# A two-layer transformer kernel on 8 cores in another order on all five engines, with another bank table and a split product

## The chip, the cores and the metric

One Trainium2 chip, 8 cores, each with its own share of the input (2 of 16 sequences) and no exchange between them. The metric is the device time of the slowest core in microseconds. Each core has TensorE (PE), VectorE (DVE), ScalarE (ACT), GpSimd (POOL) and SyncE (SP), the last used for DMA issues only.

## The reference

```python
x = L0_attn_x                                    # (16, 512, 256) f32
x = x + layernorm(attn(layernorm(x)))            # 16 heads of 16, 4 key/value heads, causal
x = x + layernorm(ffn(layernorm(x)))
# attn: q, k, v = x Wq^T, x Wk^T, x Wv^T; softmax(q k^T / 4 + causal) v; then Wo^T
# ffn:  x weight^T + (x summed over 4 slices of 64) @ disha   -> one 256x256 product
```

## The kernel before

A core has 2 sequences of 4 tiles of 128 tokens. The work is cut in two ways. Four *parts* of 256 tokens are normalised (ln1), turned (transpose_x), projected to q and k/v, split into a rounded high and a low rest (high_q, low_q, high_k, low_k) and stacked by DMAs of SyncE into QS and KS, where 64 rows hold three products high x high, low x high, high x low of one head group. The two halves of the partitions (rows 0 to 63 and 64 to 127) hold different heads, so score matmuls use 64 rows in one half or the other. The rest of QS must be zero (zero_q) and of KS minus one (ones_k).

Eight *units* are the query tiles, in the order (sequence, tile) = (0,0) (0,1) (0,2) (0,3) (1,3) (1,2) (1,1) (1,0). For each unit:
- **max** (PE, L585 to 601, 88 steps): scores of 128 queries against all their keys, one to four heads in one PSUM bank: 16 heads of 128 columns for units 0 and 7, 256 for 1 and 6, 384 for 2 and 5, 512 for 3 and 4. VectorE reduces them to the masked row maximum (max_reduce, L902).
- **split_max** (POOL, L1095, L1097), **turn_m** (PE, L607), **copy_mT** (ACT, L766), **stack_m** (SP, L416): the maxima go back into QS as one more row, so that the scores come out with the maximum already taken off.
- **s** (PE, L616, 80 tiles of 64 x 512), **Exp** into PT (ACT, L772), the causal **mask** for diagonal tiles (POOL, L1102), **pv** (PE, L632, 20 steps of 8 matmuls).
- **copy_o** (ACT, L778), **turn_o** (PE, L641), **norm_o** (DVE: reciprocal L911, product L913), **turn_o_normed** (PE, L649), **copy_oT** (L782), **out_project** (PE, L659), ln2 by squares on ACT (L791) and a power on POOL (L1033), the residual (POOL L1107 for the first three units, DVE L919 for the rest), **turn_x2** (PE, L667), **copy_x2T**, **ffn** (PE, L677), ln3 and ln4 the same way (ACT L791; POOL L1063, L1070, L1033), finish (POOL L1112 or DVE L938) and store (SP, L425).

The weights are prepared on VectorE ahead of the first reduction: sum_wf (L976), wf_rows and wo_rows (L943 to 951); wf_means (PE, L581) and wf_columns (DVE, L957) follow later.

The order of everything is written out by hand. Each engine walks through a main sequence (PE: score tiles 0 to 79; ACT: their Exp; DVE: reductions 0 to 87; POOL: the 32 masks; SP: none), and a table per engine (PE_AT and so on) places every other step behind a member of it: place 302 is behind tile 3, after what is placed at 300 and 301; negative places come ahead of tile 0. Steps with the same place run in a fixed sequence of kinds. BANKS gives, in TensorE's order, which of 8 PSUM banks each piece of work takes; bank_free makes TensorE wait for the last reader of the work that had the bank before.

## Time and profile before

| | |
|---|---|
| median of 3 runs | 105.13 us (104.85 to 115.45) |
| span of the profiled execution, slowest core | 103.3 us (all cores 103.0 to 103.3) |
| PE busy | 94.5 us, 91% |
| DVE busy | 77.9 us, 75% |
| ACT busy | 77.1 us, 75% |
| POOL busy | 63.2 us, 61% |

The busy shares are means over stages with different limits. In forty slices the page shows PE at 9 tenths or more from the fifth microsecond on, DVE full up to about 57 us, ACT from about 44 to 87 us. Ends of matmuls are modelled, so a busy PE can hide short waits.

### The profile page before, as it was taken

To read this page: it belongs to the slowest core of one execution; us is meant where nothing else is said; L and a number is where in the kernel's file an instruction comes from. 1 tells how busy PE (TensorE), PEld (TensorE's weight loads), DVE (VectorE), ACT (ScalarE), POOL (GpSimd) and SP (SyncE) were. 2 spreads that over 40 slices of the span, in tenths; PEclk is the share of its full clock that TensorE was granted. 3 is DMA by queue.
4 is the path that set the end of the run, shared out by engine and by line. 5 is a ranking of instruction groups with operands and counts; after the bars stand their busy time and mean duration, and the time that the engine had idled before them with its cause. 6 is when DMAs were issued, how large, how long until landed. Compare 5 with 4: busy or idle time off the path is not lost.

```text
span 103.3 us, 2221 instructions; the slowest of 8 cores (103.0 to 103.3 us)
## 1 busy us (share of the span) xinstructions
PE 94.5 (91%) x595; PEld 55.7 (54%) x595; DVE 77.9 (75%) x328; ACT 77.1 (75%) x186; POOL 63.2 (61%) x133
## 2 busy tenths in 40 slices
PE   4989698997999999999999899999999999999910
PEld 1338477973745735663457433644453646688800
DVE  3367999999799999999998668987982220458571
ACT  3952435262958859999899899999998999688810
POOL 7765989992678379435883217510741849268870
PEclk9999999999999999999999999999999999999995
DMA  2978466343154800200000000000000110000232
GB/s 52 296 188 253 113 190 217 100 128 79 25 202 125 294 6 3 102 6 6 0 0 0 4 9 0 3 0 6 0 10 6 57 51 0 0 0 13 69 127 102
DMA packets 8219, 7.34 MB, mean 71 GB/s; under 512 B 784, under 2 KB 7952, under 8 KB 8208
## 3 DMA queue, kind: packets, MB, share of 16 engines
q1 hardware_dynamic: 7920, 6.95, 22.2%
q10 hardware_dynamic: 288, 0.26, 0.8%
q8 instruction: 5, 0.08, 0.4%
q14 instruction: 6, 0.05, 0.3%
HBM read 2.10 MB, written 1.05 MB: 30 GB/s over the span
## 4 chain that ended last, share of the span: by engine, by line
PE 61%; DMA 10%; ACT 8%; SPq 6%; issue 5%; POOL 3%; DVE 2%; POOLq 1%; ACTq 0%
PE ps_bank L632 16%; PE ps_bank L616 11%; PE ps_bank L598 9%; DMA dish_sb<-dish 6%; PE ps_bank L659 6%; PE ps_bank L677 4%; ACT PT L772 4%; ACT ln_squares L791 4%; PE ps_bank L641 4%; SPq L359 3%; DMA QS<-q_split 2%; DMA KS<-k_split 2%; PE ps_bank L649 2%; POOL ln_rstd L1033 2%; PE ps_bank L551 2%
## 5 line engine op out<-in xcount | busy, mean ns | idle before, releaser
L902 DVE CUSTOM_DVE_ANT_0 masked_scores<-ps_bank,causal 128x128 bf16<-128x128 f32 (+3 forms) x128 | 54.0, 486 | 4.3 <-PE ps_bank L598 4.2
L772 ACT ACTIVATE PT<-ps_bank 128x512 f32<-128x512 f32 x80 | 42.2, 606 | 2.2 <-PE ps_bank L616 1.7
L1102 POOL TENSOR_SCALAR_AFFINE_SELECT PT<-PT 128x512 f32<-128x512 f32 x32 | 19.6, 634 | 12.7 <-ACT PT L772 12.6
L598 PE MATMUL ps_bank<-KS,QS 64*128 64x128 f32 (+3 forms) x128 | 22.3, 353 | 1.0 <-DMA KS<-k_split 0.7
L616 PE MATMUL ps_bank<-QS,KS 64*128 64x512 f32 x80 | 20.8, 434 | 0.0
L632 PE MATMUL ps_bank<-PT,V 128*32 128x512 f32 x160 | 20.3, 601 | 0.1
L598 PEld LDWEIGHTS ps_bank<-KS,QS 64*128 64x128 f32 x128 | 13.3, 185 | 8.9 <-DVE m_raw L902 3.3
L616 PEld LDWEIGHTS ps_bank<-QS,KS 64*128 64x128 f32 x80 | 10.5, 184 | 6.0 <-DVE m_raw L902 1.9
L1033 POOL TENSOR_TENSOR ln_rstd<-ln_veps,powexp 128x1 f32<-128x1 f32 (+1 forms) x20 | 11.8, 590 | 1.7 <-POOL ln_veps L1039 0.2
L902 DVE DVE_READ_ACCUMULATOR2_ANT m_raw<- 128x1 f32 x128 | 10.6, 82 | 0.0
L911 DVE RECIPROCAL rz<-ps_bank 128x16 f32<-128x16 f32 x8 | 2.0, 255 | 9.5 <-PE ps_bank L641 9.5
L659 PE MATMUL ps_bank<-wo_sb,oT 128*128 128x256 f32 x32 | 8.6, 395 | 0.0
L677 PE MATMUL ps_bank<-wfsum,x2T 128*128 128x256 f32 x32 | 8.1, 385 | 0.0
L632 PEld LDWEIGHTS ps_bank<-PT,V 128*32 128x32 f32 x160 | 3.9, 108 | 7.2 <-issue 4.1
L572 PE MATMUL ps_bank<-xT,wqkv_sb 128*128 128x256 f32 x32 | 7.7, 382 | 0.0
L1095 POOL CAST msplit<-m_raw 128x16 fp32r<-128x16 f32 x8 | 1.6, 196 | 10.0 <-DVE m_raw L902 9.9
L791 ACT ACTIVATE ln_squares<-ps_bank,zero 128x256 bf16<-128x256 f32 x14 | 6.6, 468 | 1.1 <-PE ps_bank L677 0.6
L659 PEld LDWEIGHTS ps_bank<-wo_sb,oT 128*128 128x128 f32 x32 | 5.5, 189 | 3.0 <-ACT oT L782 1.1
L572 PEld LDWEIGHTS ps_bank<-xT,wqkv_sb 128*128 128x128 f32 x32 | 5.9, 190 | 0.9
L457 PE MATMUL ps_bank<-warm 128*128 128x512 bf16 x12 | 4.8, 581 | 1.4 <-POOL warm L1009 1.4
L677 PEld LDWEIGHTS ps_bank<-wfsum,x2T 128*128 128x128 f32 x32 | 5.5, 190 | 0.9 <-ACT x2T L787 0.2
L778 ACT COPY oT_raw<-ps_bank 128x512 f32<-128x512 f32 x8 | 4.7, 593 | 1.7 <-PE ps_bank L632 1.6
(84 smaller groups left out, 129.1 us busy)
## 6 DMA issues: line engine op xcount, KB each, us to landing
QS<-q_split SPq DMA_DIRECT2D x9, 256.0 KB, 2.6
block_out<-xhat SPq DMA_DIRECT2D x8, 128.0 KB, 1.9
x_sb<-x SPq DMA_DIRECT2D x7, 128.0 KB, 5.0
KS<-k_split SPq DMA_DIRECT2D x12, 64.0 KB, 2.1
QS<-q_split SPq DMA_DIRECT2D x6, 128.0 KB, 2.2
wout_sb<-wout SPq DMA_DIRECT2D x1, 512.0 KB, 5.9
wqkv_sb<-wqkv SPq DMA_DIRECT2D x1, 256.0 KB, 3.3
x_sb<-x ACTq DMA_DIRECT2D x1, 128.0 KB, 2.9
```

Source lines behind the costliest of these rows:

```text
L457: nc.tensor.matmul(bank(step, n)[:], warm[:, 0:P], warm[:], start=True, stop=True)
L572: last = nc.tensor.matmul(bank("project_q", j)[:, PW * i:PW * (i + 1)], wq_sb[:, c, P * i:P * (i + 1)], xT[:, j % SLOTS, c, :], start=(c = ...
L598: last = nc.tensor.matmul(bank("max", n)[:, w * i:w * (i + 1)], QS[row:row + TILE, b, s, P * qt:P * (qt + 1)], KS[row:row + TILE, b, s % T ...
L616: nc.tensor.matmul(bank("s", s)[:].rearrange("p (h q) -> p h q", h=HG), KS[row:row + TILE, b, i, P * kt:P * (kt + 1)], QS[row:row + TILE, ...
L632: last = nc.tensor.matmul(bank("pv", u)[32 * g:32 * (g + 1), :], V1[:, LOAD_AT.index((b, kt)), g, :], PT[:, (s + i) % RING, :], start=(kt ...
L659: last = nc.tensor.matmul(bank("out_project", u)[:, 0:D], oT[:, u % KEEP, c, :], wo_sb[:, c, :], start=(c == 0), stop=(c == NC - 1), skip_ ...
L677: last = nc.tensor.matmul(bank("ffn", u)[:, 0:D], x2T[:, u % KEEP, c, :], wf_sb[:, c, :], start=(c == 0), stop=(c == NC - 1), skip_group_c ...
L772: nc.scalar.activation(PT[:, s % RING, :], bank("s", s)[:], ACT.Exp).then_inc(exp_done, 1)
L791: nc.scalar.activation(ln.squares[:, u % KEEP, :], values, ACT.Square, bias=bias, accum_out=ln.square_sum[:, u:u + 1]).then_inc(ln.square_ ...
L902: nc.vector.tensor_tensor_reduce(out=masked_scores[:, done % 3, 0:w], in0=bank("max", n)[:, w * i:w * (i + 1)], in1=causal[:, S - w:S], sc ...
L1033: nc.gpsimd.tensor_tensor(ln.rstd[:, a:a + k], ln.veps[:, a:a + k], powexp[:, 0:k], ALU.pow).then_inc(ln.rstd_done, 1)
L1102: nc.gpsimd.affine_select(out=v, in_=v, compare_op=ALU.is_ge, fill=0.0, base=0, pattern=[[0, HG], [1, P]], channel_multiplier=-1).then_inc ...
```

## The change

The engines keep their work; what is new is:
- All five order tables, and BANKS. Each step has a place of its own now, so that no two depend on the sequence of kinds.
- A max step of a unit with several heads in a bank (units 0, 1, 6, 7) now does two banks at once, and its matmuls alternate between the row halves, head by head. For one head per bank a step is one bank, as before.
- norm_o: the reciprocal (invert_z) is a step of its own, and the product of 128x256 is two instructions of 128x128 into a permuted o_sb; the rows of Wo are permuted to match on the host.
- QS is zeroed by tile and not by head: tiles 1 to 3 on ACT, 0 on DVE, 4 to 7 on POOL (1024 elements a partition each, eight in all as before), and a part waits only for its own two. Part 0's queries are stacked in 3 DMAs of 256 KB, not 6 of 128 KB.
- 11 + 2 filler matmuls at the start, not 12 + 3; one Copy of one column on ACT ahead of the rest; the wait for constants is split in two.
- oT_raw, rz and o_sb have 2 buffers, not 4. Many functions for variants (turn_blocks and others) are there and placed nowhere.

The places that the steps of the prediction use, before and after:

```diff
 PE, around unit 2's maxima and the column means
-... ffn.. max 12, 13, s0, s1, max 14, wf_means, turn_v 1, turn_m 1, max 15 ...
+... project_q 3, s0, max 12, 13, 14, s1, turn_v 2, wf_means, turn_m 1, max 15 ...
 PE, last score tiles and the end
-... s73, pv 16, turn_o 4, ffn 2, turn_o 5, s74 to s79, pv 17, pv 18, out_project 3,
-turn_o_normed 4, 5, turn_o 6, pv 19, out_project 4, turn_o 7, turn_o_normed 6, out_project 5 ...
+... s73, turn_o 4, ffn 2, pv 16, s74 to s79, pv 17, pv 18, turn_o 5, turn_o_normed 4,
+out_project 3, turn_o 6, pv 19, turn_o_normed 5, out_project 4, turn_o 7, turn_x2 3 ...
 DVE
-stats 0, apply 0-1, stats 1, 2, 3, low_k 0, apply 2-3, sum_wf, low_q 0, wf_rows, wo_rows,
-red 0 to 13, wf_columns, red 14 ...; end: ... finish 4, 5, ln4_var 7, finish 6, 7
+stats 0, zero_q 0, apply 0-1, stats 1, 2, apply 2-3, low_k 0, stats 3, sum_wf, low_q 0,
+wf_rows, wo_rows, red 0 to 14, wf_columns, red 15 ...; end: ... finish 4, ln4_var 7, finish 5, 6, 7
 ACT
-... exp 23, ln2_scale 1, scale_f 0, exp 24, 25, 26, ln3_squares 1, copy_o 2 ...
+... exp 23, ln2_scale 1, scale_f 0, ln3_squares 1, exp 24, 25, copy_o 2 ...
-... exp 33, scale_f 1, copy_mT 4, exp 34 ...; exp 54, ln3_squares 2, exp 55 ...
+... exp 34, copy_mT 4, scale_f 1, exp 35 ...; exp 54, exp 55 ...
-copy_o 6, ln2_squares 3, copy_oT 4, 5, copy_o 7, ln3_squares 3 ...
+copy_o 6, ln2_squares 3, ln3_squares 2, copy_oT 4, copy_o 7, ln3_squares 3, copy_oT 5 ...
 POOL
-... mask 15, ln2_rstd 1, slack 0, ln4_rstd 0 ...; finish_out 0, ln4_rstd 1, split_max 4 ...
+... mask 15, slack 0, ln2_rstd 1, ln4_rstd 0 ...; slack 1, mask 27, ln4_rstd 1, split_m 4 ...
 SP
-high_k 0, low_k 0, high_q 0, low_q 0 (halves), high_q 1, low_q 1, low_k 1, high_k 1, stack_m 0 ...
+high_k 0, low_k 0, high_q 0, low_q 0, high_q 1, low_q 1, high_k 1, stack_m 0, low_k 1 ...
```

The new functions that change instructions:

```diff
 def max_tile(n):
+    items = MAX_STEPS[n]              # two banks where a bank holds several heads
+    for item in items:
+        bank_free("max", item)
...
-    for i in range(k):
-        last = nc.tensor.matmul(bank("max", n)[:, w * i:w * (i + 1)], ...)
-    last.then_inc(max_in_psum, 1)
+    for k in range(heads):
+        for item in items:
+            _, r, s, _ = MAX_ITEMS[item]
+            last = nc.tensor.matmul(bank("max", item)[:, w * k:w * (k + 1)],
+                                    QS[TILE * r:TILE * (r + 1), b, s + k, tokens],
+                                    KS[TILE * r:TILE * (r + 1), b, (s + k) % TG, 0:w], ...)
+            if k == heads - 1:
+                last.then_inc(max_in_psum, 1)

 def norm_o(u):
-    nc.vector.tensor_tensor(o_sb[:, u % KEEP, :].rearrange("p (g h d) -> p h g d", g=KVH, h=HG),
-                            turned[:, :, :, 0:DH], rz_u.unsqueeze(3).broadcast_to([P, HG, KVH, DH]),
-                            ALU.mult).then_inc(o_normed, 1)
+    for c in range(NC):
+        last = nc.vector.tensor_tensor(o_sb[:, n % 2, c].rearrange("p (g k d) -> p k g d", g=KVH, d=DH),
+                                       turned[:, c, :, :, 0:DH],
+                                       rz_u[:, c].unsqueeze(3).broadcast_to([P, HG // NC, KVH, DH]),
+                                       ALU.mult)
+    last.then_inc(o_normed, 1)
```

## Rows read from the trace of the kernel before

**Rows 1.** The slowest core: span and mean granted clock of TensorE.

```profile
core 0: 103.3 us, clock 0.989
```

**Rows 2.** Busy time by stage: PE, PEld, DVE, ACT, POOL, clock, DMA.

```profile
16.20:26.40 10.20, 9.20 (x57) 7.03 (x56) 10.10 (x69) 4.37 (x11) 7.72 (x13) 1.00 0.42 126
26.40:57.40 31.00, 30.63 (x186) 17.05 (x184) 29.85 (x102) 26.85 (x66) 20.79 (x41) 1.00 0.19 62
57.40:86.40 29.00, 28.84 (x223) 14.00 (x224) 18.26 (x100) 27.42 (x62) 12.23 (x26) 1.00 0.04 13
86.40:98.70 12.30, 12.25 (x72) 9.36 (x70) 6.75 (x18) 10.14 (x37) 8.43 (x24) 1.00 0.07 23
98.70:103.30 4.60, 0.00 (x0) 0.00 (x0) 1.94 (x6) 0.00 (x0) 1.54 (x4) 0.76 0.33 114
```

**Rows 3.** The chain of waits from 55 to 57.5 us.

```profile
55.28 0.15 ACT ln_squares L791
...
56.28 0.55 POOL ln_rstd L1033
...
57.43 0.30 PE ps_bank L607
```

**Rows 4.** The chain of waits at the end.

```profile
96.65 1.45 ACT ln_squares L791 x5
...
100.54 0.48 DVE xhat L938
```

**Rows 5.** The chain of waits at the start: start us, us, what.

```profile
5.16 6.20 DMA dish_sb<-dish
...
11.39 0.91 DVE wfsum L976
```

**Rows 6.** DMA issues of the query stacks: count, KB, median us to landing.

```profile
QS<-q_split SPq DMA_DIRECT2D x9, 256.0 KB, 2.6
...
QS<-q_split SPq DMA_DIRECT2D x6, 128.0 KB, 2.2
```

**Rows 7.** Timeline of VectorE: start us, us, instruction, [idle before <-releaser].

```profile
16.41 0.28 DVE L902 CUSTOM_DVE_ANT_0 masked_scores<-ps_bank,causal 128x128 bf16<-128x128 f32 x1
16.62 0.28 DVE L902 CUSTOM_DVE_ANT_0 masked_scores<-ps_bank,causal 128x128 bf16<-128x128 f32 x1
...
26.94 0.69 DVE L957 TENSOR_TENSOR wfsum<-wfrow,ps_bank 128x512 f32<-128x512 f32 x1 [0.55 <-PE ps_bank L581]
...
58.45 0.56 DVE L902 CUSTOM_DVE_ANT_0 masked_scores<-ps_bank,causal 128x384 bf16<-128x384 f32 x1 [0.96 <-PE ps_bank L598]
```

**Rows 8.** Groups of instructions by form: busy us, mean ns.

```profile
L902 DVE CUSTOM_DVE_ANT_0 masked_scores<-ps_bank,causal 128x256 bf16<-128x256 f32 x32 | 11.3, 420 | 0.9 <-PE ps_bank L598 0.9
...
L902 DVE CUSTOM_DVE_ANT_0 masked_scores<-ps_bank,causal 128x128 bf16<-128x128 f32 x32 | 7.1, 284 | 0.4 <-PE ps_bank L598 0.4
L913 DVE TENSOR_TENSOR o_sb<-ps_bank,rz 128x256 f32<-128x256 f32 x8 | 3.4, 425 | 0.3
```

**Rows 9.** Timelines of ScalarE and GpSimd.

```profile
49.58 0.56 ACT L803 ACTIVATE osum<-ps_bank,zero,ln_rstd 128x256 f32<-128x256 f32 x1 [0.72 <-POOL ln_rstd L1033]
...
71.16 0.53 ACT L791 ACTIVATE ln_squares<-tsum,neg_mean 128x256 bf16<-128x256 f32 x1
...
49.51 0.74 POOL L1107 TENSOR_TENSOR tsum<-y_norm,x_sb 128x256 f32<-128x256 f32 x1
```

**Rows 10.** The chain of waits on TensorE: scores and maxima.

```profile
60.95 0.47 PE ps_bank L616 x4
...
70.90 0.68 PE ps_bank L598 x8
...
75.84 0.50 PE ps_bank L598 x8
```

**Rows 11.** Who waited for whom: us in total, times, longest us.

```profile
PEld ps_bank L598 <- DVE m_raw L902: 3.3, 8, 0.8
```

**Rows 12.** Timeline of VectorE at the end.

```profile
99.91 1.11 DVE L938 SCALAR_TENSOR_TENSOR xhat<-ps_bank,ln_rstd,tsum 128x256 f32<-128x256 f32 x2
```

More of the change, by code:

```diff
@@ L55 @@
+    "scale_f": {0: 2302, 1: 3402},
 }
 DVE_AT = {
[L57 to L66 removed]
@@ L67 @@
-    "copy_oT": dict(enumerate([8702], 7)),
-    "ln2_var": dict(enumerate([8703], 7)),
-    "ln2_apply": dict(enumerate([8700, 8701, 8702, 8704, 8704], 3)),
-    "copy_x2T": dict(enumerate([8705], 7)),
-    "ln4_var": dict(enumerate([8706], 7)),
-    "finish_last": dict(enumerate([8703, 8704, 8705, 8705, 8706, 8706], 2)),
+    "zero_q": {0: -998},
+    "ln1_stats": {0: -999, 1: -995, 2: -994, 3: -990},
+    "ln1_apply": {0: -997, 1: -996, 2: -993, 3: -992},
+    "low_q": {0: -988},
+    "low_k": {0: -991},
@@ new lines @@
+    "sum_wf": {0: -989},
+    "wo_rows": {0: -986},
+    "wf_rows": {0: -987},
+    "wf_columns": {0: 1401},
+    "invert_z": {0: 2501, 1: 3701, 2: 5501, 3: 7501, 4: 8701, 5: 8703, 6: 8704, 7: 8708},
+    "norm_o": {0: 2601, 1: 3801, 2: 5502, 3: 7701, 4: 8702, 5: 8705, 6: 8706, 7: 8709},
+    "copy_oT": {7: 8711},
+    "ln2_var": {7: 8713},
+    "ln2_apply": {3: 8707, 4: 8710, 5: 8712, 6: 8715, 7: 8716},
+    "copy_x2T": {7: 8717},
+    "ln4_var": {7: 8720},
+    "finish_out": {2: 8714, 3: 8718, 4: 8719, 5: 8721, 6: 8722, 7: 8723},
@@ L113, in sandwich_kernel @@
+WOUT_BEHIND = 8
+EPS_BY_DVE = []
+SQUARES = {"ln2_var": "ln2_squares", "ln4_var": "ln4_squares"}
 def sandwich_kernel(nc, x, wqkv, wout, dish2, out):
@@ L453, in _, with keep_clock @@
         def _(pe):
-            def keep_clock(step, n):
-                for _ in range(KEEP_AT.get(step, {}).get(n, 0)):
-                    nc.tensor.matmul(bank(step, n)[:], warm[:, 0:P], warm[:], start=True, stop=True)
-            def keep_clock_early(n):
+            def keep_clock(to, n):
                 for _ in range(n):
-                    nc.tensor.matmul(spare_bank[:], warm[:, 0:P], warm[:], start=True, stop=True)
+                    nc.tensor.matmul(to[:], warm[:, 0:P], warm[:], start=True, stop=True)
             def bank_free(step, n):
@@ L687, in _ @@
                 for u in at(PE_AT, "turn_m", place):
-                    transpose_m(u)
+                    turn_m(u)
+                for u in at(PE_AT, "turn_o", place):
+                    turn_o(u)
+                for u in at(PE_AT, "turn_o_normed", place):
+                    turn_o_normed(u)
                 for i in at(PE_AT, "pv", place):
@@ L808, in _ @@
             act.wait_ge(zero_ready, 1)
-            for i in range(ZERO_STEPS - 1):
-                zero_q(i)
+            nc.scalar.copy(first[:], zero[:]).then_inc(first_done, 1)
             for place in places(ACT_AT, len(TILES)):
```

902 lines of the change are left out of this document (531 added, 371 removed), and 19 rows, old and new, of tables (ACT_AT, PE_AT).

## The prediction

> **What bounds the kernel now.** I read the cores first: all spans lie within 0.3 us (the table above), and the granted clock of the slowest was 0.989 of full speed, its upper level [rows 1]. So one core can be followed, and no disturbed die is in it. The profiled execution took 103.3 us, the median run 105.13 us; 1.83 us lie around the span, and I carry them over unchanged.
>
> Then the busy time by stage [rows 2]. From 16.2 to 57.4 us VectorE is full (10.10 of 10.20, then 29.85 of 31.0): it reduces the masked maxima of the 8 units, and a unit's scores can't be made before its maxima are reduced, split, turned, copied and stacked by a DMA. From 57.4 to 98.7 us TensorE is full (28.84 of 29.0, 12.25 of 12.3), with ScalarE close behind up to 86.4 us (27.42 of 29.0). The last 4.6 us hold no matmul. A busy TensorE is a modelled one, so I took the chain of waits too: from turn_m(4) at 57.43 us [rows 3] it runs through TensorE alone, until it leaves it for ScalarE's squares at 96.65 us [rows 4]. The reader is to see three limits, one after the other: a change in order can save only what the limiting engine of the stage waits for, or what makes its own work shorter.
>
> **The start, up to 16.2 us.** VectorE's first maximum comes after sum_wf, which starts at 11.39 us, within 0.03 us of the last weight transfer's landing (5.16 + 6.20) [rows 5]; low_q(0) stands behind it, and both row centrings too. In the new order the same four steps stand behind the same transfer, in the same sequence. What is moved ahead of it (zero_q(0), apply of tiles 2 and 3, low_k(0), stats(3)) lay before 11.39 us already, with waits for x between. On SyncE the three halved issues of part 0 fall away: it was six issues of 128 KB and becomes three of 256 KB, at 2.6 against 2.2 us to landing [rows 6]. Unit 0's queries are there some 0.4 us later, at about 15.6 us (sum_wf's end at 12.3, some 0.7 for low_q and its issue, 2.6 to landing), which is still ahead of 16.2 us where VectorE gets to them. Cost 0, gain 0: VectorE's wait for the weights covers it. If that cover were gone, 0.4 us.
>
> The first scores get better placed: stack_m(0) no longer stands behind low_k(1) and high_k(1) on SyncE, and s0 no longer behind max 12, which waited for keys. I read about 1.2 us off the first Exp. Nothing comes of it by itself, as unit 1's scores hang on VectorE.
>
> **VectorE's stage, 16.2 to 57.4 us.** Its visible holes are 0.55 us ahead of wf_columns [rows 7] and small ones. wf_columns waited for the column means, which TensorE could make only once the stacked keys of part 1 had let max 12 go. Now a third reduction stands ahead of wf_columns, and wf_means comes 3 steps further on in TensorE's order, but the keys of part 1 are needed no earlier. I take the hole as closed: gain 0.55.
>
> Against it stands the normalising product in two instructions. No row shows half a product. A 128x256 product takes 425 ns [rows 8]. The nearest rows for a halving are the reductions: 284 ns for 128 columns, 420 for 256 [rows 8], and back to back they start 0.21 us apart at 128 columns [rows 7], which is 0.07 less than one lasts. Two halves by duration: 2 x (425 - 136) = 578, that is 153 ns more; by distance of starts, 153 - 70 = 83 ns more. The lower bound is nothing (same elements), the upper 153 ns. I take 0.08 us, as the two halves have no wait between them. Three lie in this stage: 0.24 lost. The other five are in TensorE's stage, where VectorE is idle for a third of the time [rows 2]: 0 (if VectorE were late there, 0.08 each). Net gain on VectorE: 0.31 us.
>
> Whether it reaches the end of the stage is another matter. At 57.43 us TensorE's turn_m(4) was released by POOL, whose split waited for ln4_rstd(1), which waited for ScalarE's ln4_squares(1) at 55.28 us [rows 3]; that order is kept. VectorE's last reduction of unit 4 had ended shortly before, so both lines arrive together. On ScalarE's line one thing changes. ln3_squares(1) stood behind three Exp; now it comes right behind scale_f(0) and waits for POOL's residual. scale_f(0) began at 49.58, POOL's residual at 49.51 for 0.74 us [rows 9]: ScalarE will stand some 0.2 us, then run the square it ran later before. Queued behind it are exp 24 and all that follows, on which TensorE's banks hang. Slack(0) now runs ahead of ln2_rstd(1) on POOL, which gives back 0.2 us. So I carry the 0.31 us to turn_m(4), rounded to 0.3.
>
> **TensorE's stage, 57.4 to 98.7 us.** The work is the same. Two things can shorten it. Two 64-row matmuls in different row halves run side by side: four scores took 0.47 us, or 0.23 per pair of 512 columns [rows 10]. Before, eight maxima of 256 columns ran as two in the upper half, two in the lower, and took 0.68 us; eight of 128 columns took 0.50 us [rows 10]. The change alternates the halves head by head. By the pair's rate eight of 256 would be 4 x 0.115 = 0.46 and eight of 128 would be 0.23: 2 x 0.22 + 2 x 0.27 = 1.0 us for units 6 and 7. That is the upper bound, the lower is 0. But 0.50 us for eight of 128 is 0.0625 us for each, though only half of them had a neighbour in their own half: what paces these is most likely the weight load that each one needs, and alternating doesn't remove it. I take 0.2 us, near the lower end, for the first matmuls of 256 alone.
>
> Here a rule can be weighed against the row. The Trainium skill, "TensorE: Matmul & The Clock Gate", section "Part 3: Packing small matmuls", says that matmuls in different row groups start about 4 ns apart and their weight loads overlap too. By it the alternation would be worth the full 1.0 us and the time would be 103.9 us; by the row of eight 128-column maxima it is worth a fifth of that.
>
> The second is where work moves. ln3_squares(2), 0.53 us of ScalarE and a read of its sum [rows 9], leaves the Exp stream and goes to the end, between ln2_squares(3) and copy_oT(4). While TensorE bounds, that gives nothing, and at the end it makes copy_oT(4) and what is queued behind it 0.6 us later; but ScalarE was idle for 2.2 of those 12.3 us (10.14 busy) [rows 2], and out_project(4) now has turn_o(5), turn_o(6) and a pv step ahead of it. Sum 0. turn_o(5) moves from between the score tiles to behind pv 18: the same 0.4 us on the same engine, 0.
>
> **The bank table.** TensorE waits for the last reader of a bank. Counted from unit 2 on up to the last maxima, 5 steps of the old table take a bank whose last work lies at most 4 steps back, and 16 of the new one. In the old kernel such waits on weight loads came 8 times from VectorE, 3.3 us, 0.41 each [rows 11]. Of the new short ones I followed the steps ahead of each: nearly all have a pv step (1.0 us) or a transpose group between writer and next writer, in which the reader gets done. Taken as 0; upper bound below.
>
> **The end, behind 98.7 us.** finish(5) now stands behind ln4_var(7) on VectorE, and its store behind it on SyncE. Before, finish(6) began at 99.91 us [rows 12] and finish(7) at 100.54 us [rows 4], so VectorE has 0.15 us of air between them and needs 0.48 for one more finish; and one more store is issued ahead of the last. It costs between 0 (if finish(5) runs while the last rstd is made) and 0.48 us. I take 0.1.
>
> **Sum.** 103.3 - 0.3 (VectorE's hole less the split products) - 0.2 (alternation) + 0.1 (end) = 102.9 us of span; with 1.83 us around it 104.7 us.
>
> **The rivals.**
> - *All of it arrives.* The hole (0.55), the 0.96 us hole at 58.45 [rows 7], which would close if turn_m(4) came earlier, the full 1.0 us of alternation, and nothing lost: 2.5 us, 102.6 us. For it: every hole had a cause in the order. Against it: the spacing of the 128-column maxima, and POOL's power for ln4 at 56.28 [rows 3], which still stands ahead of the split of unit 4.
> - *The alternation runs at the pair's full rate* and the rest as forecast: 0.8 us more than taken, 103.9 us. For it: score pairs do run at 0.23 us [rows 10]. Against it: the eight maxima at 0.50.
> - *The short bank turns decide; slower.* If 6 of the 11 additional short turns wait 0.41 us each, that is 2.5 us, 107.6 us with the gains lost. It decides from the point on where the reader of a bank lags by more than the one pv step in between, the likeliest place being s58 and s59, which take the banks of s55 and s56, with ScalarE two to three tiles behind TensorE. For it: ScalarE is 27.42 of 29.0 busy there. Against it: the pv step in between.
> - *The tail stalls.* ln3_squares(2) ahead of copy_oT(4) makes TensorE wait in the chain oT, out_project, rstd, x2T, each link late by up to 0.6 us, twice: 1.2 us, 106.0 us.
> - *The change does nothing*, every limit stays where it is: 105.1 us.
>
> **How the numbers follow.** What a measurement of this kernel can tell from no change is about 2%, 2.1 us. Chances: the forecast with its neighbourhood, the unchanged case included (103.8 to 105.5 us), 0.46; alternation at full rate 0.08; tail 0.08; all arrives 0.20, spread over 102.2 to 103.2 us, so that 0.17 lie below 103.0; bank turns 0.18, spread over 106.3 us (three waits, no gain) to 109, so that 0.12 lie above 107.2. That makes faster 0.17, within 2% 0.71, slower 0.12. The range 102.6 to 107.2 us leaves out 0.08 of the first rival and 0.12 of the last.
>
> **What the new profile would show.** Step by step: sum_wf again right behind its transfer, the first reduction near 16.2 us; no hole at wf_columns; the product in 2 x about 0.28 us; turn_m(4) at about 57.1 us; eight maxima of 128 columns still near 0.5 us and not 0.25; TensorE full from there, the last matmul near 98.3 us; 4.6 to 4.7 us behind it. I am wrong if TensorE's chain shows waits for ScalarE or VectorE between 57 and 86 us (banks), if the turn of unit 4 comes late on POOL, if the first reduction isn't near 16.2 us, or if the last stretch behind the matmuls is over 5 us.

## The result: 3.3% slower

The kernel after takes 108.47 us (median of four executions, 108.29 to 109.14) beside 105.09 us (three executions, 104.85 to 105.13) for the kernel before: a ratio of 1.0334 with a 95% interval of 1.030 to 1.037. In some executions of every kernel the cores of one die or of both run at a granted clock near 0.83; such executions are left out of all times below, and such cores out of all comparisons of cores. The view of the cores of after (span and mean granted clock):

```profile
core 0: 104.3 us, clock 0.997
core 1: 104.8 us, clock 0.986
core 2: 106.4 us, clock 0.984
core 3: 104.4 us, clock 0.990
...
die 1 (median of its cores): 104.7 us, clock 0.988
```

Before, all cores lay within 0.3 us. Now seven lie between 104.3 and 105.2 us, and one stands 1.7 us above their middle. It isn't always the same one, nor always one alone: in the second execution it was core 3 with 106.7 us, in the fourth cores 4 and 6 with 106.3 and 107.1. So there are two losses to find, one that all cores have and one that a single core has. The busy time by stage of core 0, an ordinary core, with the columns of [rows 2]:

```profile
16.20:26.40 10.20, 10.20 (x72) 7.90 (x71) 10.19 (x69) 5.27 (x14) 5.96 (x12) 1.00 0.33 100
26.40:57.40 31.00, 30.73 (x186) 17.33 (x184) 30.27 (x108) 26.63 (x65) 22.01 (x43) 1.00 0.22 66
57.40:86.40 29.00, 28.84 (x224) 13.77 (x224) 17.89 (x99) 27.33 (x59) 11.90 (x25) 1.00 0.03 8
86.40:98.70 12.30, 12.10 (x70) 9.13 (x68) 6.62 (x21) 10.39 (x38) 8.75 (x24) 1.00 0.08 27
98.70:104.30 5.60, 0.00 (x0) 0.00 (x0) 2.04 (x6) 0.00 (x0) 1.69 (x5) 0.95 0.33 108
```

The middle is near what was forecast: VectorE busy 30.27 of 31.0 where it had 29.85 [rows 2]. What is new stands at both ends. The table has the starts of the steps read from the timelines, as medians over the eight cores; "behind" is from the end of the last matmul to the end of the span.

| | first reduction | from it to turn_m(4) | to pv 19 | to the last matmul's end | behind it |
|---|---|---|---|---|---|
| before | 16.14 | 41.11 | 30.11 | 11.11 | 4.65 |
| after | 16.94 | 40.35 | 30.00 | 11.44 | 5.86 |
| difference | +0.8 | -0.76 | -0.1 | +0.3 | +1.2 |

That is 1.5 us on an ordinary core. The slowest core adds another 1.5 us (it stands 1.7 us above the median core, where it stood 0.2 us above it before), and 0.2 us more lie around the span (2.05 instead of 1.83). Together that is 3.2 of the 3.3 us measured; the rest is rounding and the difference between medians of stages and of sums.

**The head, core 0.** The timeline of VectorE and GpSimd (start, duration, engine, line, operation; in brackets the idle time ahead and what ended it):

```profile
5.55 0.95 POOL L1201 MEMSET QS<- 128x1024 f32 x1
5.63 1.33 DVE L948 TENSOR_SCALAR xhat<-x_sb,ln_mv,ln_rstd 128x256 f32<-128x256 f32 x2 [0.18 <-POOL ln_rstd L1205]
...
15.33 1.41 DVE L1099 TENSOR_SCALAR wo_sb<-wout_sb,w_mv 128x256 f32<-128x256 f32 x2
15.39 0.95 POOL L1171 MEMSET KS<- 128x1024 f32 x1
16.66 1.28 POOL L1257 TENSOR_TENSOR q_split<-q_whole,q_split 128x512 fp32r<-128x512 f32 x1 [0.32 <-ACT q_whole L795]
16.75 0.29 DVE L979 CUSTOM_DVE_ANT_0 masked_scores<-ps_bank,causal 128x128 bf16<-128x128 f32 x1
```

Twice a memset of GpSimd runs beside a pair of VectorE's tensor_scalar, and twice the pair takes 0.6 us longer or more: 1.33 us where the same pair took 0.74 before, 1.41 where it took 0.62 to 0.81 on the cores of the kernel before. The first is zero_q(4). The old zero_q(0) had a `pool.wait_ge(xhat_dve, 2)` in front of it that held it until the applies were done; the diff removes it. The second is ones_k(1), which stood far behind.

**The head, core 2.** TensorE's timeline of core 0, and then of core 2, whose start is the same up to 0.5 us:

```profile
6.79 0.67 PE L561 MATMUL ps_bank<-identf,xhat 128*128 128x128 f32 x4 [1.22 <-DVE xhat L948]
```
```profile
3.48 2.77 PE L481 MATMUL ps_bank<-warm 128*128 128x512 bf16 x6
7.28 1.09 PE L561 MATMUL ps_bank<-identf,xhat 128*128 128x128 f32 x4 [1.03 <-DVE xhat L948]
8.16 1.06 PE L481 MATMUL ps_bank<-warm 128*128 128x512 bf16 x2
9.13 1.90 PE L574 MATMUL ps_bank<-xT,wqkv_sb 128*128 128x256 f32 x4
```

Four transposes take 1.09 us instead of 0.67, and four projections of keys and values 1.90 us, where core 0 needed 1.10: core 2 is at the lower of TensorE's two levels (1.2 GHz) there, and its clock records show the upper one only from 10.7 us on. It had stood idle for 1.03 us, between the last filler and the late transpose. The idle time alone doesn't tell the cores apart: core 0 stood idle for 1.22 us, cores 5 and 6 for 1.5. Their clock records show the upper level from 4.7 to 4.9 us on, while their fillers still ran. Cores 1 and 3 ran all 11 fillers without it, as core 2 did, but had it at 6.3 and 6.7 us; why core 2 alone had it only at 10.7 isn't shown. Its first maximum comes at 17.68 us (core 0: 15.97), and these 1.7 us it carries to the end.

**The end, core 0.** VectorE and GpSimd again, the last matmul having ended at 98.53 us:

```profile
98.28 0.55 POOL L1205 TENSOR_TENSOR ln_rstd<-ln_veps,powexp 128x1 f32<-128x1 f32 x1
98.91 0.19 POOL L1243 TENSOR_SCALAR slack<-ln_square_sum 128x1 f32<-128x1 f32 x1
99.14 0.43 DVE L1071 BATCH_NORM_STATS2 ln_stats<-ps_bank 128x6 f32<-128x256 f32 x1 [1.06 <-POOL slack L1243]
99.55 1.18 POOL L1205 TENSOR_TENSOR ln_rstd<-ln_veps,powexp 128x1 f32<-128x1 f32 x2
99.95 1.29 DVE L1086 SCALAR_TENSOR_TENSOR xhat<-ps_bank,ln_rstd,tsum 128x256 f32<-128x256 f32 x3
```

ln4_var(7) waits 1.06 us, not for its matmul but for slack4(7), a column of 128 numbers that stands behind ln4_rstd(5) in GpSimd's order. finish_out(5) is queued behind ln4_var(7). The three last finish_out start 1.42, 1.82 and 2.23 us behind the last matmul's end, where they started 0.29 us ahead of it, 1.26 and 1.89 us behind it before [rows 4, 12]. The last is only 0.34 us late; the other 0.8 us lie behind it (3.07 us from its end to the end of the span, 2.28 before). There three stores now leave within 0.8 us instead of 2.2, and the last one lands 2.6 us after its issue instead of 1.9. That the nearness of the stores makes it slow fits; no run moves the stores alone.

### The profile page after: what moved, and what is told of

Read it like the earlier page. It is cut to its first block, busy times and chain, and to the rows that moved or that the text cites. A ratio compares the mean times of both kernels' runs of the same rounds, so it can differ in the third digit from the quotient of the medians.

```text
span 106.4 us, 2245 instructions; the slowest of 8 cores (104.3 to 106.4 us)
## 1 busy us (share of the span) xinstructions
PE 96.0 (90%) x593; PEld 56.5 (53%) x593; DVE 78.9 (74%) x336; ACT 77.2 (73%) x187; POOL 63.8 (60%) x133
## 4 chain that ended last, share of the span: by engine, by line
PE 67%; POOL 7%; DMA 5%; issue 5%; DVE 5%; ACT 4%; SPq 3%; POOLq 0%; ACTq 0%
PE ps_bank L661 18%; PE ps_bank L643 13%; PE ps_bank L621 12%; PE ps_bank L595 4%; PE ps_bank L574 4%; PE ps_bank L690 4%; POOL ln_rstd L1205 4%; PE ps_bank L671 3%; DMA x_sb<-x 3%; DMA QS<-q_split 2%; ACT PT L803 2%; PE ps_bank L561 2%; PE ps_bank L634 2%; PE ps_bank L680 2%; SPq L388 2%
## 5 line engine op out<-in xcount | busy, mean ns | idle before, releaser
L1276 POOL TENSOR_SCALAR_AFFINE_SELECT PT<-PT 128x512 f32<-128x512 f32 x32 | 19.6, 638 | 12.0 <-ACT PT L803 11.9
L643 PE MATMUL ps_bank<-QS,KS 64*128 64x512 f32 x80 | 21.7, 441 | 0.0
L979 DVE DVE_READ_ACCUMULATOR2_ANT m_raw<- 128x1 f32 x128 | 10.7, 84 | 0.0
L757 ACT COPY xT<-ps_bank 128x512 f32<-128x512 f32 x4 | 2.3, 586 | 7.8 <-PE ps_bank L561 7.8
L481 PE MATMUL ps_bank<-warm 128*128 128x512 bf16 x13 | 5.9, 632 | 1.4 <-POOL warm L1177 1.4
```

The costliest lines, as they stand in the source:

```text
L481: nc.tensor.matmul(to[:], warm[:, 0:P], warm[:], start=True, stop=True)
L643: nc.tensor.matmul(bank("s", s)[:].rearrange("p (h q) -> p h q", h=HG), KS[TILE * r:TILE * (r + 1), b, i, P * kt:P * (kt + 1)], QS[TILE * ...
L979: nc.vector.tensor_tensor_reduce(out=masked_scores[:, done % 3, 0:w], in0=bank("max", n)[:, w * k:w * (k + 1)], in1=causal[:, S - w:S], sc ...
L1276: nc.gpsimd.affine_select(out=v, in_=v, compare_op=ALU.is_ge, fill=0.0, base=0, pattern=[[0, HG], [1, P]], channel_multiplier=-1).then_inc ...
```

## The experiments

Two theories for the head: A, the memset beside the applies; D, the memset (ones_k) beside wo_rows. For its slow core: B or G, the fewer fillers, with H, the late transpose, as the rival of G. For the tail: C and F, the orders; E, one place of slack4(7); I, the moved ln3_squares(2).

### The head's wait and its fillers: a_wait, a_fill, a_head

```diff
 # a_wait; a_head has both
             def zero_q(tile):
+                if tile == 4:
+                    pool.wait_ge(xhat_dve, 2)
 # a_fill
-FILLERS = 11
+FILLERS = 12
-                    keep_clock(spare_bank, 2)
+                    keep_clock(spare_bank, 3)
```

> The kernel after, with one wait put back: GpSimd's zero_q(4) waits until VectorE's first two ln1_apply are done, as its first zero_q did before. Theory A (a memset of GpSimd beside the two ln1_apply, which slows them, is what the head lost): the pair takes 0.74 us instead of 1.33, the first transpose starts 2.7 to 2.9 us after its last x slice has landed instead of 3.5 on every core, TensorE's idle time ahead of it falls from about 1.0 to 1.2 us to about 0.5, every core's granted clock is at 1.0 by 7 us, and the slowest core loses its 1.7 us too: 108.5 less 0.6 less 1.7 = 106.2 us. Theory B (the clock hangs on the number of fillers alone): only the 0.6 us come back, one core still shows the lower clock up to about 10.7 us: 107.9 us.

> The kernel after with 12 fillers ahead of the first transposes instead of 11 and 3 behind them instead of 2, as before; the missing wait stays missing. Theory A (contention is the cause, and the clock falls only because TensorE then idles): the idle time ahead of the first transpose shrinks by one filler (0.2 to 0.4 us) and stays near 0.8 us, the first transpose still starts 3.5 us after the landing; whether the slow core's clock holds is open in it, and the other cores gain nothing: between 106.8 and 108.5 us. Theory B (the number of fillers alone decides on the clock): every core is at 1.0 by 7 us and only the 1.7 us of the slowest core come back: 106.8 us.

> The kernel after with both: the wait of zero_q(4) and 12 fillers ahead, 3 behind. Both theories of the head: first transpose 2.7 to 2.9 us after the landing and the clock at 1.0 on every core by 7 us, so all that the head lost comes back, 106.1 us (108.5 less 0.6 less 1.7), and the remaining 1.0 us over the kernel before lie behind the last matmul and in the stage ahead of it. If this run is not faster than the one with the wait alone by more than 0.3 us, the fillers were no cause of their own.

Measured: a_wait 108.86 us (one execution), a_fill 109.0 and 108.76 us (ratio 1.035, 1.030 to 1.041), a_head 108.6 and 110.35 us. All lie above what either theory had named (106.2 or 107.9, 106.8 to 108.5, and 106.1). The median cores: 104.45, 104.8, 104.8. The wait does what theory A says of the applies: the pair is back at 0.74 us, and the first transpose starts 2.7 us after the second x slice has landed instead of 3.3 (2.7 before; the 3.5 of the expectations counted from the first slice). Of the 0.6 us, 0.4 reach turn_m(4) (56.99 instead of 57.36). But each of the three still has its slow core, and neither A nor B had foreseen where. Core 1 of a_wait, VectorE and GpSimd, and then its busy time by window:

```profile
15.69 2.43 DVE L1099 TENSOR_SCALAR wo_sb<-wout_sb,w_mv 128x256 f32<-128x256 f32 x2
15.75 0.95 POOL L1171 MEMSET KS<- 128x1024 f32 x1
16.67 1.31 POOL L1259 TENSOR_TENSOR q_split<-q_whole,q_split 128x512 fp32r<-128x512 f32 x1
18.05 0.28 DVE L979 CUSTOM_DVE_ANT_0 masked_scores<-ps_bank,causal 128x128 bf16<-128x128 f32 x1
```
```profile
16.00:18.00 2.00, 2.00 (x24) 1.56 (x24) 2.00 (x2) 1.31 (x4) 2.00 (x3) 1.00 0.38 128
18.00:19.00 1.00, 0.01 (x2) 0.00 (x0) 1.00 (x10) 0.28 (x2) 1.00 (x1) 0.99 0.78 268
19.00:22.40 3.40, 3.38 (x10) 2.69 (x11) 3.40 (x29) 0.00 (x0) 1.07 (x5) 0.50 0.41 118
22.40:26.00 3.60, 3.60 (x25) 2.88 (x24) 2.86 (x17) 2.27 (x7) 0.48 (x1) 1.00 0.02 6
```

Here VectorE loses twice: its first tensor_scalar stands until ones_k(1) is done, its second until GpSimd's next product, low_q(1), is. The pair takes 2.43 us, the reductions start 1.5 us late, the banks of the maxima stay full, TensorE idles for the whole of 18 to 19 us, and then its clock is granted at half (1.2 GHz) for 3.4 us. turn_m(0) comes at 23.53 us, 2.6 us behind the median core. Core 4 of a_fill and cores 1 and 2 of a_head show the same. On four other cores (core 3 of a_head, 5 of a_tail, 6 of a_end, 1 of a_tail2) the pair takes 2.4 to 2.5 us too, but TensorE idles for 0.85 to 0.92 us instead of 1.01 to 1.24, its clock stays at the upper level, and turn_m(0) comes about 1 us late instead of 2.0 to 2.6. On core 0 of after low_q(1) had come 0.32 us later, having waited for ScalarE, and VectorE had got in between. The Trainium skill, page "SBUF — State Buffer", section "Who interferes with whom", says that such a VectorE instruction and a GpSimd one need the same pair of ports, that the one that comes first has it for its whole length, and that the other "fully blocks"; with memset and product as neighbours the trace agrees (0.6 to 0.8 us lost beside a memset of 0.95 us, another 1.0 us beside the product of 1.31 us; where the pair came first, as on core 0 of a_wait, it took 0.75 us and the memset 1.09). Not every neighbour does it. In the kernel before GpSimd's own applies ran beside the same pair (timeline of core 0):

```profile
14.91 2.46 POOL L1055 TENSOR_SCALAR xhat<-x_sb,ln_mv,ln_rstd 128x256 f32<-128x256 f32 x2
15.48 0.81 DVE L951 TENSOR_SCALAR wo_sb<-wout_sb,w_mv 128x256 f32<-128x256 f32 x2
```

and VectorE lost 0.2 us at most: the same pair took 0.62 us on the cores where GpSimd did something else. There the rule of full blocking doesn't show.

### One part each: a_ones, b_nowait, a_ones_fill, b_fill11

```diff
 # a_ones; a_ones_fill has a_fill's edit too
-    "ones_k": {0: -999, 1: -988},
+    "ones_k": {0: -999, 1: -983},
 # b_nowait: the kernel before
-                if i == 0:
-                    pool.wait_ge(xhat_dve, 2)
 # b_fill11: the kernel before
-KEEP_AT = {'transpose_x': {0: 12}}
+KEEP_AT = {'transpose_x': {0: 11}}
-                    keep_clock_early(3)
+                    keep_clock_early(2)
```

> The kernel after with GpSimd's ones_k(1) (a memset of 0.95 us) moved behind low_k(1), so that it no longer runs beside VectorE's two subtractions of wo_rows. Theory D (the slowest core is made there: the memset, and on some cores GpSimd's next product low_q(1) too, keep VectorE's two instructions back, 1.5 us on most cores and 2.4 to 2.5 us on the unlucky ones; the first reductions are then late, TensorE idles 0.9 to 1.2 us and its clock is granted at half for 3.4 us): the pair takes 0.75 to 0.9 us on all cores, no core shows the idle stretch near 18 us or the second stretch at the lower clock, the cores lie within 1 us of one another and the time is 108.5 less about 2.0 for the slowest core and 0 to 0.4 for all: 106.2 to 106.6 us. Rival (the clock falls through the fillers or the late first transpose, whatever VectorE does): one core still at 0.97 and 106.3 us, 108.0 to 108.5 us.

> The kernel before without the wait of its first zero_q on GpSimd for VectorE's first two ln1_apply, the one part of the change alone. Theory A (the memset beside the applies costs them 0.6 us): the pair takes 1.3 us, the first transpose starts 3.3 to 3.5 us after its x slice landed instead of 2.7, and of this 0.3 to 0.6 us reach the end, since the weights' transfer and VectorE's work on them end at their own time: 105.4 to 105.8 us beside 105.2. Rival (it also costs the clock of one core as in the kernel after): a core near 0.97 and 107 us.

> The kernel after with ones_k(1) moved behind low_k(1) and 12 fillers ahead of, 3 behind the first transposes. With ones_k(1) moved alone, half of the runs still had one or two cores 1.9 to 2.0 us above the median core at a mean clock of 0.97. Theory G (what is left of the slow core is a clock that the fewer fillers let rise late, or fall again before the projections): no run shows a core more than 1 us above the median of its cores, median core 104.7, time 107.4 us. Rival H (it comes from TensorE's idle time between the fillers and the late first transpose, or from the first maxima's wait, which the fillers do not close): runs of 108.5 us remain among them.

> The kernel before with 11 fillers and 2 behind, the one part of the change alone. Theory G: in about half of the runs one core is 1.5 to 2 us longer than the median core at a clock near 0.97, so a median of 105.2 to 107 us with a wide range. Rival H: as before, 105.2 us with every core within 0.5 us of the others, because in this kernel the transposes start 0.6 to 0.8 us earlier and leave less idle time behind the fillers.

Measured: a_ones 108.14 us (107.60 to 108.68; ratio 1.029, 1.022 to 1.036), b_nowait 105.20 us (0.9995, 0.997 to 1.002), a_ones_fill 107.30 us (107.08 to 107.58; 1.021, 1.019 to 1.023), b_fill11 104.99 us (0.999, 0.996 to 1.001).

In a_ones the pair takes 0.62 us on all cores, so D holds for the contention, but its time (106.2 to 106.6 us) was wrong: two of four executions had no slow core (107.6 and 107.8 us), two still had one (108.5 and 108.7). And the first reduction didn't come earlier. Core 0 of a_ones:

```profile
15.99 0.66 PE L621 MATMUL ps_bank<-KS,QS 64*128 64x128 f32 x8 [0.67 <-DMA QS<-q_split]
16.77 0.29 DVE L979 CUSTOM_DVE_ANT_0 masked_scores<-ps_bank,causal 128x128 bf16<-128x128 f32 x1 [0.66 <-PE ps_bank L621]
```

Unit 0's first maximum starts at 15.99 us, 0.7 us later than before, because the queries land late, and VectorE now waits 0.66 us for it: the contention of an ordinary core had cost nothing. With the fillers of before as well the slow core is gone, as G said, and nothing else changes (median core 104.85). In the kernel before neither part alone changes the time: without the wait its first transpose starts 0.6 us later, the median core's span grows by 0.2 us (103.3 instead of 103.1), and the time stays, where A had named 105.4 to 105.8; with the fewer fillers everything stays, as H had said, so the number of fillers alone isn't the cause. Counting the executions of all kernels in which a core stands 1.2 us or more above the median core:

```
ones_k(1) beside wo_rows (after and seven variants of it)     22 of 25
ones_k(1) moved, 11 fillers and 2                              2 of  4
ones_k(1) moved, 12 fillers and 3 (six variants)               0 of 49
kernel before, without its wait / with 11 fillers and 2        0 of 9 / 0 of 12
```

So the slow core has two makers, and each takes two parts of the change. One is ones_k(1) with low_q(1) close behind it. The other is a late first transpose with fewer fillers: an idle TensorE, and a clock that comes late or falls. For this one the counts are small: with the late transpose, 2 of 4 executions with 11 and 2 fillers against none of 4 with 12 and 3 (the other 45 of the 49 have the wait back too). The traces add to them: the clock is late or falls at the first transposes on five cores in all, each of a kernel with fewer fillers and without the wait (core 2 of after, core 0 of a_tail2, core 2 of a_end, cores 4 and 6 of a_end_ln3). Core 2 of a_end (below) has it in its clock:

```profile
5.00:7.40 2.40, 0.30 (x2) 0.14 (x2) 2.17 (x4) 0.00 (x0) 2.11 (x4) 1.00 0.94 289
7.40:10.80 3.40, 3.40 (x10) 2.22 (x11) 2.78 (x11) 1.53 (x2) 2.12 (x5) 0.50 0.78 241
10.80:16.20 5.40, 4.63 (x24) 3.88 (x24) 4.28 (x14) 1.89 (x6) 4.34 (x6) 1.00 0.42 124
```

TensorE was busy for 0.30 of 2.40 us (idle for 2.1 us ahead of its first transpose) and then ran 3.4 us at half. On core 0 of the same execution it was busy for 1.06 of those 2.40 us, and its clock stayed.

### The tail: a_tail, a_tail2, a_end, a_end_ln3

```diff
 # a_end: POOL_AT
-    "slack4": {... 5: 3112, 6: 3114, 7: 3116},
+    "slack4": {... 5: 3112, 6: 3114, 7: 3114.5},
 # a_end_ln3: that, and in ACT_AT
-    "ln3_squares": {0: 2201, 1: 2303, 2: 7903, ...
+    "ln3_squares": {0: 2201, 1: 2303, 2: 5401, ...
 # a_tail: the places of the tail's steps in ACT_AT, DVE_AT and POOL_AT put in the order of before, as
-    "copy_oT": {... 4: 7904, 5: 7907, 6: 7909},
+    "copy_oT": {... 4: 7903, 5: 7904, 6: 7909},
-    "finish_out": {2: 8714, 3: 8718, 4: 8719, 5: 8721, 6: 8722, 7: 8723},
+    "finish_out": {2: 8714, 3: 8717, 4: 8719, 5: 8720, 6: 8722, 7: 8723},
 # a_tail2: in PE_AT too, with new banks from turn_o(4) on
-    "turn_o": {... 4: 7301, 5: 7903, 6: 7906, 7: 7910},
+    "turn_o": {... 4: 7301, 5: 7303, 6: 7906, 7: 7909},
```

> The kernel after with the orders of the kernel before in the tail on ScalarE, VectorE and GpSimd (ln3_squares(2) back behind exp tile 54, slack4(2) back into the masks, copies of oT ahead, ln4_var and finish_out in the order of before, finish_out(1) back ahead of the last masks); TensorE's order and the banks stay those of after. Theory C (GpSimd's order and late start bound the tail): from the start of pv 19 to the end of the span 15.9 us instead of 17.2 (core 0), GpSimd's first ln2_rstd(4) some 0.5 to 1 us earlier, 4.7 us behind the last matmul instead of 5.8: 108.5 less 1.1 to 1.3 = 107.2 to 107.4 us. Rival (TensorE's new order, with turn_o(5) behind pv 18 and the transposes mixed with the projections, makes the tail long): under 0.3 us gained, 108.2 to 108.5 us.

> The kernel after with slack4(7) one place earlier on GpSimd, ahead of ln4_rstd(5). Theory E (VectorE's ln4_var(7) stands 1.06 us waiting for slack4(7), and finish_out(5), (6) and (7) and their stores queue behind it): the variance begins 0.4 us behind the last matmul instead of 0.6 us with no wait, finish_out(5) at about 99.5 instead of 99.95 (core 0's times), the three stores spread, and 5.3 us lie behind the last matmul instead of 5.8: about 0.4 us less on every core. Rival (GpSimd alone is the bound of the end, whatever stands in front): its last ln4_rstd ends at the same 100.7 and nothing is gained.

> The kernel after with the whole tail of the kernel before, on TensorE too (turn_o(4), ffn(2), turn_o(5) ahead of tile 74, and from pv 17 on its order, with banks given by the order in which they come free), besides ScalarE, VectorE and GpSimd. Theory F (the four orders only work together; with TensorE's order of after and the others of before its matmuls ran 0.7 us later): from pv 19 to the last matmul's end 11.1 us instead of 11.45, 4.7 us behind it instead of 5.8, so 1.4 us less on every core: median core span 103.0 to 103.2 us, and 107.0 us in all while one core still loses its 2 us in the head. Rival (the split product or the tile maxima's new order pass their delay on to the tail): 11.45 us and more than 5 us remain.

> The kernel after with slack4(7) one place earlier (which alone took 1.1 us off the stretch behind the last matmul: 4.8 instead of 5.9 us) and ln3_squares(2) back behind exp tile 54 on ScalarE. Theory I (the squares moved into the tail hold up copy_oT(4) and with it TensorE there by 0.33 us, from pv 19 to the last matmul 11.44 us instead of 11.11): 11.1 to 11.2 us in that stretch, median core 103.4 to 103.5 instead of 103.8. Rival (TensorE's own order makes the 0.33 us): 11.4 us stays, and 103.8.

| | time, us | ratio (interval) | turn_m(4) to pv 19 | to the last matmul's end | behind it |
|---|---|---|---|---|---|
| after | 108.47 | 1.033 (1.030 to 1.037) | 30.0 | 11.44 | 5.86 |
| a_tail | 108.00 | 1.024 (1.014 to 1.033) | 30.1 | 12.18 | 4.6 |
| a_end | 107.54 | 1.022 (1.018 to 1.027) | 30.0 | 11.44 | 4.8 |
| a_tail2 | 108.23 | 1.028 (1.021 to 1.035) | 31.1 | 11.16 | 4.8 |
| a_end_ln3 | 107.30 | 1.021 (1.018 to 1.023) | 30.0 | 11.44 | 4.9 |

The same stretch of a_end, core 0 (last matmul's end 98.75 us):

```profile
97.85 0.46 POOL L1243 TENSOR_SCALAR slack<-ln_square_sum 128x1 f32<-128x1 f32 x2
98.86 0.43 DVE L1071 BATCH_NORM_STATS2 ln_stats<-ps_bank 128x6 f32<-128x256 f32 x1 [0.57 <-PE ps_bank L711]
99.67 1.56 DVE L1086 SCALAR_TENSOR_TENSOR xhat<-ps_bank,ln_rstd,tsum 128x256 f32<-128x256 f32 x3
```

(a_tail's executions range from 106.83 to 109.38 us, with a slow core in three of the four.) One place of a 0.19 us instruction gives back 1.0 us of the 1.2, twice what E had reckoned: the variance now waits for its matmul, finish_out(5) starts at 0.92 us behind the last matmul instead of 1.42, the last at 2.0 instead of 2.23, and the stores have room. E's rival (GpSimd as the bound) falls. Theory I falls too: ln3_squares(2) back in its old place leaves 11.44 us as they are. a_tail gets the short end, 4.6 us, but pays 0.74 us in front of it, presumably because ScalarE's order of before and TensorE's of after make each other wait. a_tail2 brings the 11.16 us and the short end, and loses 1.1 us ahead of pv 19: in my table of banks tile 79 got one that an Exp still held (TensorE, core 3):

```profile
82.63 0.96 PE L642 MATMUL ps_bank<-QS,KS 64*128 64x512 f32 x5
83.81 0.49 PE L642 MATMUL ps_bank<-QS,KS 64*128 64x512 f32 x1 [0.22 <-ACT PT L802]
```

That this row is the whole of the 1.1 us isn't shown; with another table (below) 30.4 us stand there.

### Putting it together: a_best, c_half, c_noalt, c_prod, c_tail

a_best is the kernel after with the edits of a_ones, a_wait, a_fill and a_end. Each of the c kernels adds one to it:

```diff
 # c_half: the queries of part 0 stacked in two halves of 128 tokens, as before
-                    stack_low_q(j)
+                    stack_low_q(j, 0 if j == 0 else None)
+                    if j == 0:
+                        stack_low_q(0, 1)
+                        stack_high_q(0, 1)
 # c_noalt: max_tile
-                for k in range(heads):
-                    for item in items:
+                for item in items:
+                    for k in range(heads):
 # c_prod: norm_o
-                for c in range(NC):
-                    last = nc.vector.tensor_tensor(o_sb[:, n % 2, c]...
+                nc.vector.tensor_tensor(o_sb[:, n % 2]...
 # c_tail: a_tail2's orders, banks given by the times that the trace shows them free
```

> The kernel after with four edits: ones_k(1) behind low_k(1), zero_q(4) waiting for VectorE's first two ln1_apply, 12 fillers ahead and 3 behind, and slack4(7) one place earlier. If what was found adds up: first transpose 2.9 us after its x slice instead of 3.5, worth 0.4 us at turn_m(4) on the median core (56.9 to 57.0), 4.8 us behind the last matmul instead of 5.9, median core 103.3 to 103.4, and no core more than 1 us above it: 105.6 us, within 0.5 us of the kernel before. If a core still loses its clock, 107.0 us.

> The version of four edits (105.64 us) with the queries of the first part stacked in two halves of 128 tokens each (six transfers, the first three for unit 0 alone), as before. Theory J (unit 0's maxima wait for a transfer of 256 tokens in place of 128, and the first reduction with them): first maximum 11.4 to 11.5 us after the second x slice landed instead of 11.9, first reduction 12.1 to 12.3 instead of 12.7, and 0.3 to 0.5 us less at the end: 105.2 to 105.3 us. Rival (VectorE's work on the weights or the three further transfers ahead of part 1's stacks eat it): first maximum earlier, nothing at the end, 105.6 us.

> The version of four edits with the two row halves of a maximum step no longer alternating: all heads of the first, then all of the second, as before. Theory K (the alternation saves only TensorE time that VectorE hides, the stage being VectorE's): from the first reduction to turn_m(4) 40.3 to 40.4 us as it is, 105.6 to 105.7 us. Rival L (the alternation is a good part of the 0.76 us): 40.6 us or more, 105.8 us or more.

> The version of four edits with the normalising product in one instruction again (and the rows of wo in their order of before). By the measured pairs (0.49 us for two, 0.42 for one) it gives back 0.07 us at each of the three products in VectorE's stage: 40.1 to 40.2 us from the first reduction to turn_m(4) instead of 40.3, 105.4 us. If the pair overlaps with what follows it, nothing: 40.3 and 105.6 us.

> The version of four edits with the tail orders of the kernel before on all four engines and banks given by when the trace shows them free. Theory F again: 30.1 us from turn_m(4) to pv 19 (30.0 now, turn_o(5) moves ahead), 11.1 to 11.2 us from pv 19 to the last matmul's end instead of 11.45, 4.7 us behind it instead of 4.9, so 0.4 us less: 105.2 us. If the banks stall a tile again, 31 us stand ahead of pv 19 and the time is 106.2 us or more; if TensorE's order is no cause, 11.4 us stay.

| | time, us | ratio (interval) | first reduction | to turn_m(4) | to pv 19 | to the last matmul's end | behind |
|---|---|---|---|---|---|---|---|
| a_best | 105.56 | 1.0046 (1.0032 to 1.0061) | 16.48 | 40.3 | 30.0 | 11.45 | 4.9 |
| c_half | 105.03 | 0.9990 (0.9971 to 1.0009) | 16.14 | 40.3 | 30.0 | 11.44 | 4.9 |
| c_noalt | 105.66 | 1.0045 (1.0029 to 1.0061) | 16.52 | 40.3 | 30.0 | 11.44 | 5.0 |
| c_prod | 105.61 | 1.0041 (1.0026 to 1.0056) | 16.54 | 40.2 | 30.0 | 11.44 | 4.9 |
| c_tail | 105.40 | 1.0023 (1.0006 to 1.0041) | 16.59 | 40.3 | 30.4 | 11.16 | 4.6 |

a_best came out as added up (105.6 expected; the 105.64 us in the texts above counts every execution), with all cores within 0.4 us of one another. c_half bears out J: unit 0's first maximum starts 11.4 us after the second x slice instead of 11.9, and with 0.5 us less the kernel is level with the one before. That is more than the 0.34 us that the first reduction gains; 0.3 us of it lie around the span, and why isn't known, so that J has 0.2 to 0.3 us of the time. c_noalt bears out K: alternating the halves head by head is worth 0.02 us here, both in VectorE's stage and from turn_m(4) to pv 19 (30.00 and 30.02 us). c_prod misses: 0.2 us (0.07 for each of three products) had been expected in the stage, and 0.07 arrive (40.32, then 40.25). VectorE's busy time in it does fall by 0.18 us (39.90, then 39.72), but 0.12 of that come back as idle time; the time can't tell. In c_tail TensorE's old order brings 0.3 us ahead of the last matmul and 0.3 behind it, and costs 0.4 ahead of pv 19: 0.2 us net in the stages, half of what was expected, and 0.16 us in the time, within the intervals. From turn_m(4) to the last matmul's end the kernel before needs 41.22 us, after 41.44 and c_tail 41.54: the 0.2 us that TensorE lost there no run gives back. turn_o_normed(5), which after makes behind pv 19, may have moved work across that line; its share isn't shown.

### A version of it all: d_halftail, d_all

d_halftail is a_best with the edits of c_half and c_tail, d_all has c_prod's too.

> The version of four edits with the stacks of the first part in halves and the tail orders of before with their bank table. If the two gains add, 105.03 less 0.2 = 104.8 us, 0.3 under the kernel before: first reduction 12.2 us after the second x slice, 40.3 us to turn_m(4), 30.4 to pv 19, 11.15 to the last matmul's end, 4.6 behind it. If the tail's gain is lost because a core that reaches it earlier meets the same waits, 105.0 us.

> The same with the product in one instruction too, which alone took 0.07 us off the stretch from the first reduction to turn_m(4): 104.7 to 104.75 us, and no difference from the run beside it that can be told apart from its interval.

Neither has an execution that can be timed. The cores at the upper clock were 102.6 us in the middle (18 cores, 102.2 to 103.0) in d_halftail and 102.5 us (28 cores, 102.1 to 102.9) in d_all, beside 103.0 us (68 cores, 102.2 to 103.6) in the kernel before, on the same chip. That speaks for some 0.4 to 0.5 us, a little more than the 0.3 reckoned. That the device time follows isn't shown.

## Why the prediction was wrong

**Where it held.** VectorE's stage: the hole at wf_columns is gone, the product takes 0.49 us for two where one took 0.42, a little under the 0.08 us more that I put down; of the 0.24 us that I charged for three of them, c_prod shows 0.07 at turn_m(4). The gain was larger than my 0.3 us: 0.76 from the first reduction to turn_m(4), because VectorE's other small holes closed too (1.1 us idle in this stretch before, 0.4 now). That turn_m(4) came at 57.08 us on core 0, where I had named 57.1, is luck: there a start 0.55 us later and a stage 0.55 us shorter than forecast cancel. ln3_squares(2) in the tail costs nothing, as said, and of the short turns in the table of banks none became a wait (TensorE 28.84 of 29.0 busy in its stage, before and after). The end of the old kernel was read rightly too: in the tail the orders matter more than the work.

**The step that failed first: "Cost 0, gain 0" for the start.** I let sum_wf's transfer cover everything ahead of it. It does cover it for sum_wf, which starts at 11.38 us as before, but the first maxima hang on another chain: x, apply, transpose, keys and queries, three transfers. That chain got 0.6 us longer by the memset beside the applies and 0.5 us by the wider stack (12.5 us from the second x slice to the first maximum, 11.4 before; in this execution the slice landed 0.3 us earlier, so the first maximum is 0.75 us late in the middle of the cores). For the stack I had 0.4 us and "at about 15.6 us, still ahead of 16.2"; the first maximum was made at 15.97 us, and the first reduction came at 16.75 us on core 0, 16.94 in the middle of the cores. The marker that I named (first reduction near 16.2) showed it. I overlooked the removed wait: it is in the diff, and the prediction has no term for it, nor asks which engine it had protected.

**The step that wasn't there: the slowest core.** I followed one core, because all were alike before [rows 1]. What counts is the slowest of eight, and the prediction has no term for the lost fillers or for the moved ones_k(1), which puts them at nothing without a reason. On an ordinary core they do cost nothing. With the late transpose and with low_q(1) close behind they give a core now and then a late stretch, mostly at the lower clock, 1.7 us here, and there are eight cores to hit.

**The end: "I take 0.1".** It was 1.2 us. The range of 0 to 0.48 that I gave came from VectorE's room for one more finish_out. Two things were not in it: that slack4(7) would stand behind ln4_rstd(5) on GpSimd, with ln4_var(7) waiting for it and finish_out(5) behind that; and that the last store, with two others close ahead of it, would take 0.7 us longer to land (why isn't shown). The tail rival had 106.0 us (104.7 and its 1.2 make 105.9), the right place and nearly the right price, but its cause, ln3_squares(2), is ruled out by a_end_ln3.

**The alternation: "I take 0.2 us".** 0.02 by c_noalt. On core 0 eight maxima of 128 columns took 0.40 us where I had named 0.5, but little of it reaches the stage. That weight loads pace these matmuls stays a guess; no run separates it. The Trainium skill's rule from "TensorE: Matmul & The Clock Gate", section "Part 3: Packing small matmuls", by which I had reckoned 1.0 us, doesn't show in the time of this kernel.

**turn_o moved behind pv 18, "0".** Between pv 19 and the end of its matmuls TensorE lost 0.3 us, of which 0.1 came back ahead of pv 19. c_tail takes the order back and has 11.16 us instead of 11.45 there, but 30.4 instead of 30.0 ahead of it; so the 0.2 us left are measured, and which step makes them stays open.

By terms, for the profiled execution: forecast 104.7; the head 0.8 more, VectorE's stage 0.45 less, TensorE's stage and its last matmuls 0.4 more (alternation and order), the end 1.1, the slow core 1.5, around the span 0.2: 108.3 us, beside 108.45 measured.

## What to carry to other kernels

A wait that guards no data may guard a neighbour: before a memset of GpSimd is let free, look which VectorE instruction runs at that time. Cost the end of a kernel by what the last engine's queue waits for, one small instruction after the other, and look at how close together the last stores leave; there one place of a 0.19 us instruction was worth 1.0 us. Where the slowest of several cores sets the time, a stretch that only now and then goes wrong has to be costed by its worst, with the granted clock of every core beside it.

## What the hardware showed that I had not expected

- A 0.95 us memset of GpSimd keeps a VectorE tensor_scalar of 0.35 us waiting to its end (pairs of 0.62 to 0.74 us took 1.3 to 1.4, up to 2.5 with a product behind the memset), while GpSimd's tensor_scalar of 1.23 us beside the same pair costs it about 0.2 us (0.81 instead of 0.62). A few tenths of a microsecond in the product's start decide between 1.41 and 2.43 us, which is one reason why eight cores with one program differ by 1 us and more.
- TensorE's clock fell to half for 3.4 us on seven cores, four times after 1.0 to 1.2 us of idle time near 18 us, three times after 2.0 to 2.1 us ahead of the first transposes (0.30 of 2.40 us busy in a_end). Idle time alone doesn't tell when: it held through 1.5 us ahead of the first transposes on cores 5 and 6 of after.
- Around the span lie 1.74 us in the kernel before and 2.0 to 2.2 in most variants of the kernel after, but 1.80 in c_half and 1.72 in a_tail. No run tells why.
